# Fused attention and mixture-of-experts block: first routing weights spread by TensorE, 36 units held in high and low parts

### Which function is being tuned?

```python
x = x + conv(_ln_c(x), ...)      # attention over C in 8 heads, averaged over T, with a gate from two small layers
t = _to_tokens(x)                # (B, T*F, C)
u = _ln_t(t)                     # normalised over C
w = softmax(mean(u, axis=0) @ Wr + br)                 # (token, 8 experts), the same for every b
h = relu(bn(einsum('bfd,edh->bfeh', u, W1) + b1))      # layer 1
h = relu(bn(einsum('bfeh,ehk->bfek', h, W2) + b2))     # layer 2
y = einsum('bfeh,ehd->bfed', h, Wo) + bo               # layer 3
t = t + einsum('bfed,fe->bfd', y, w)
```

### What does the change do?

- After the softmax, eight transposes on TensorE bring the weights to 72 rows of PSUM in three groups (`route_parts`); ScalarE writes their high part and VectorE the low part of the middle group to `route_T`. Four products with a column that is a one in two rows spread the weights of experts 0 to 3, first half, over the 128 partitions (`spread`), and ScalarE copies them to `w_buf`. The other 12 of the 16 spreading loads stay; the load of `route_T` from DRAM goes.
- 36 units are held instead of 32 (`STORE`); the four new ones, 32 to 35, are the first in layer 3. All held units are taken in three fp32r products; the low part of those at odd places is made by VectorE, of those at even places by GpSimd. There are 3 buffers for the high parts, not 2.
- Layer 2 alternates between two PSUM banks from unit 22 on, before from unit 32 on.
- `bo` no longer comes as a float32 product, copied to SBUF and added to x by GpSimd; one fp32r product of 72 rows adds it to each of the eight sums in PSUM.
- The scaling of W2 moves from ScalarE to GpSimd, a second Newton step of the first batch moves to VectorE, and the last k_T copies of the first batch move from ScalarE to VectorE.
- `PLAN` is new for all engines: 85 products with zeros are in it, 76 before, and layer 3 begins at step 249 of TensorE, at 230 before. A part of it is shown.

```diff
 UPB = E * HALVES
-STORE = 32
+STORE = 36
 OUT_SLOTS = 3
-STORED_SLOTS = 2
+STORED_SLOTS = 3
+
+WHOLE = 0
+SECOND_BANK = 22
 SPANS = 2
...
+GROUPS = 3
+BO_ROWS = (GROUPS - 1) * HD + E
+LOW_HIGH, HIGH_LOW = slice(HD, HD + E), slice(2 * HD, 2 * HD + E)
+
+SPREAD = 4
+
 ADDED = ((0, 0), (2, 0), (0, 1), (2, 1), (1, 0), (3, 0), (1, 1), (3, 1))
-SUMMED = (0, 2, 1, 3)
-
-ON_VECTOR = PIECES_OF[CPB - 1] - 1
+
+ON_VECTOR = (PIECES_OF[CPB - 1] - 2, PIECES_OF[CPB - 1] - 1)
...
+STORED = tuple(range(2 * UPB, STORE)) + tuple(range(2 * UPB))
+EXTRA = STORE - 2 * UPB
+
+FIRST_OVER = 24
...
 
 TABLE = {"column_of": HD, "ident": P, "centre": P, "prm": 5 * 2 * E, "bq": FH, "se1": R, "wr": HD, "br": E, "se2": C}
...
-        xn_late = [[sb(f"xn_{kind}{b}", [C, N], F32R) for b in range(1, B)] for kind in ("hi", "lo")]
+        xn_late = [[sb(f"xn_{kind}{b}", [C, N], F32R) for b in range(2, B)] for kind in ("hi", "lo")]
...
-        bo = sb("bo_sb", [E, C])
+        bo_raw = sb("bo_raw", [BO_ROWS, C])
+        bo = sb("bo_parts", [BO_ROWS, C], F32R)
+        route_pad = sb("route_pad", [P, TQ, GROUPS * HD])
+        column_r = sb("column_r", [P, HD], F32R)
+        route_T = sb("route_T", [BO_ROWS, N], F32R)
...
+        xn_second = [sb(f"xn_{kind}1", [C, N], F32R) for kind in ("hi", "lo")]
...
         def bank2(u):
 
-            return 2 if u < STORE or u % 2 == 0 else 0
+            return 2 if u < SECOND_BANK or u % 2 == 0 else 0
...
         def acc(b, j):
 
-            return ps[:, (3 if b < STORE // UPB else 5) + j]
+            return ps[:, (3 if b < 2 else 5) + j]
...
         def logits_ps(b):
 
-            bank = tok_ps[:, 0] if b < B - 1 else ps[:, 0]
+            bank = tok_ps[:, 0] if b < B - 1 else att_ps[:, 0]
             return bank[:, 0:GROUP], bank[:, GROUP:2 * GROUP]
...
+        def whole(n):
+
+            return n < WHOLE and n % 2 == 1
+
+        def parted(n):
+
+            return sum(1 for v in range(n + 1) if not whole(v))
+
         def columns(j):
             return slice(j * BANK, (j + 1) * BANK)
+
+        def k_first(b):
+
+            return HG // 2 if b else HG - 1
...
-        K_FIRST = HG // 2
-        Q_COPIES = FH + HG - K_FIRST
...
+                sp.wait_ge(zeroed, 3)
+                for rows in (slice(0, E), HIGH_LOW, LOW_HIGH):
+                    sp.dma_start(bo_raw[rows], bo_in).then_inc(bo_loaded, 16)
...
                 for j in range(HALVES):
-                    for e in range(E):
+                    for e in range(0 if j else SPREAD, E):
                         sp.dma_start(w_buf[:, e, columns(j)], route_rows[e, columns(j)].unsqueeze(0).to_broadcast([P, BANK])
                                      ).then_inc(route_loaded[j][e], 16)
-                        if e == 0 and j == 0:
-                            sp.wait_ge(attn_ready, B)
-                            sp.dma_start(route_T[:], route_rows[:]).then_inc(route_T_loaded, 16)
...
                 pool.memset(zeros[:], 0.0).then_inc(zeroed, 1)
+                link(pool.memset(bo_raw[:], 0.0))
+                pool.memset(route_pad[:], 0.0).then_inc(padded, 1)
...
+                    if s == "scale_second":
+                        pool.wait_ge(prm_ready, 1)
+                        pool.wait_ge(w_T_loaded[W2], 16)
+                        es = slice(b * E // 2, (b + 1) * E // 2)
+                        pool.tensor_tensor(w_T[W2][:, es], w_T[W2][:, es], scale_all[:, NORM2][:, es].unsqueeze(2).to_broadcast(
+                            [P, E // 2, P]), ALU.mult).then_inc(w2_scaled, 1)
...
-                        bb, e, j = place(b)
+                        a = STORED[b]
+                        bb, e, j = place(a)
                         pool.wait_ge(route_loaded[j][e], 16)
-                        pool.wait_ge(h2_ready, b + 1)
-                        pool.tensor_tensor(h2[b][:], h2[b][:], w_buf[:, e, columns(j)], ALU.mult).then_inc(stored_weighed, 1)
+                        pool.wait_ge(h2_ready, a + 1)
+                        pool.tensor_tensor(h2[a][:], h2[a][:], w_buf[:, e, columns(j)], ALU.mult).then_inc(stored_weighed, 1)
                     if s == "stored_low_even":
-                        a = 2 * b
-                        pool.wait_ge(stored_hi_ready, b + 1)
-                        pool.tensor_tensor(stored_lo[a][:], h2[a][:], stored_hi[:, b % STORED_SLOTS].bitcast(F32),
+                        n = 2 * b
+                        pool.wait_ge(stored_hi_ready, parted(n))
+                        pool.tensor_tensor(stored_lo[STORED[n]][:], h2[STORED[n]][:], stored_hi[:, (parted(n) - 1) % STORED_SLOTS].bitcast(F32),
                                            ALU.subtract).then_inc(stored_lo_even, 1)
-                    if s == "add_bo":
-
-                        if b == 0:
-                            for j in range(HALVES):
-                                pool.wait_ge(bo_sum_ready, j + 1)
-                        bb = SUMMED[b]
-                        pool.tensor_tensor(x1[:, bb], x1[:, bb], bo_sum[:], ALU.add).then_inc(bo_added, 1)
 
             @block.tensor
             def _(pe):
+                def add_bias(b, j):
+                    pe.wait_ge(bo_ready, 1)
+                    pe.wait_ge(route_T_ready, j + 1)
+                    pe.matmul(acc(b, j), bo[:], route_T[:, columns(j)], start=False, stop=False)
+
                 def layer1(u):
                     b, e, j = place(u)
...
-                        pe.wait_ge(logits_added, B)
+                        pe.wait_ge(xm_ready, B)
...
                     pe.matmul(z, w_hi[W2][:, e], h1_hi[:, u % 2], start=True, stop=False)
                     pe.matmul(z, w_lo[W2][:, e], h1_hi[:, u % 2], start=False, stop=False)
                     wait_low(pe, u)
                     pe.matmul(z, w_hi[W2][:, e], h1_lo[:, u % 2], start=False, stop=True).then_inc(z2_full, 1)
 
-                def layer3_stored(a):
+                def layer3_stored(n):
+                    a = STORED[n]
                     b, e, j = place(a)
-                    if e == 0:
+                    if e == 0 and b == 2:
+
+                        pe.wait_ge(xn_lo_ready, HALVES * B)
+                    if e == 0 and b < 2:
 
                         pe.wait_ge(attn_T_ready, B)
                         pe.wait_ge(route_T_copied, 1)
+                        pe.wait_ge(route_T_ready, HALVES)
+                        if b == 0:
+                            for i in range(max(SPREAD - 2, 0), SPREAD):
+                                pe.wait_ge(route_loaded[0][i], 16)
                         wait(pe, out_ready, ADDED.index((b - 1, j)) + 1 if b else 0)
-                    if a == 0:
+                    if n == 0:
 
                         pe.wait_ge(wo_lo_ready, 1)
                     z = acc(b, j)
-                    if a % 2:
-                        pe.wait_ge(stored_weighed, a + 1)
-                        pe.matmul(z, wo_raw[:, e], h2[a][:], start=(e == 0), stop=(e == E - 1)).then_inc(stored_added, 1)
+                    last = closing[b, j] == ("layer3_stored", n)
+                    if last:
+                        add_bias(b, j)
+                    if whole(n):
+                        pe.wait_ge(stored_weighed, n + 1)
+                        pe.matmul(z, wo_raw[:, e], h2[a][:], start=(e == 0), stop=last).then_inc(stored_added, 1)
                     else:
-                        hi = stored_hi[:, a // 2 % STORED_SLOTS]
-                        pe.wait_ge(stored_hi_ready, a // 2 + 1)
+                        hi = stored_hi[:, (parted(n) - 1) % STORED_SLOTS]
+                        pe.wait_ge(stored_hi_ready, parted(n))
                         pe.matmul(z, wo_hi[:, e], hi, start=(e == 0), stop=False)
                         pe.matmul(z, wo_lo[:, e], hi, start=False, stop=False)
-                        pe.wait_ge(stored_lo_even, a // 2 + 1)
-                        pe.matmul(z, wo_hi[:, e], stored_lo[a][:], start=False, stop=(e == E - 1)).then_inc(stored_added, 1)
+                        if a % 2:
+                            pe.wait_ge(stored_lo_odd, (n - WHOLE) // 2 + 1)
+                        else:
+                            pe.wait_ge(stored_lo_even, n // 2 + 1)
+                        pe.matmul(z, wo_hi[:, e], stored_lo[a][:], start=False, stop=last).then_inc(stored_added, 1)
 
                 def layer3(u):
                     b, e, j = place(u)
@@ -719,15 +780,26 @@
                     if u == STORE:
 
                         pe.wait_ge(wo_lo_ready, 1)
-                        pe.wait_ge(bo_sum_ready, HALVES)
-                    if e == 0 and b > STORE // UPB:
+                        pe.wait_ge(xn_lo_ready, HALVES * B)
+                    if u == STORE:
+                        pe.wait_ge(stored_added, 1)
+                    if e == 0 and b == B - 1:
                         pe.wait_ge(out_ready, ADDED.index((b - 1, j)) + 1)
                     z = acc(b, j)
+                    last = closing[b, j] == ("layer3", u)
+                    if last:
```

(199 more changed lines are left out.)

112 lines of the change are left out of this document (43 added, 69 removed), and 30 rows, old and new, of the table PLAN.

### What did one profiled run look like?

One profiled execution on the slowest core, in us unless ns is written; L12 is line 12 of the kernel. 1 busy time (PEld: TensorE's weight loads), 2 busy tenths in 40 slices (PEclk: granted clock), 3 DMA queues, 4 the chain that ended last, 5 costly groups with the idle time before them and its releaser, 6 DMA issues.

```text
span 246.0 us, 4833 instructions; the slowest of 8 cores (242.4 to 246.0 us)
## 1 busy us (share of the span) xinstructions
PE 228.1 (93%) x1595; PEld 173.3 (70%) x1595; DVE 183.5 (75%) x493; ACT 149.7 (61%) x372; POOL 134.2 (55%) x187
## 2 busy tenths in 40 slices
PE   8479989898998999999999968999999999999994
PEld 8478878755776786778767545687777866768773
DVE  0587598999999898998575655787676736739993
ACT  2002897578658879976996883735554534445531
POOL 3146304347635664266225422999898999996000
PEclk9959999999999999999999999799999999999998
DMA  6999998831767845000200019999002010010101
GB/s 176 279 273 301 397 331 260 203 140 31 286 201 213 301 137 208 1 3 0 89 1 1 3 17 106 122 232 219 1 0 85 1 69 19 0 44 0 45 19 67
DMA packets 8048, 30.02 MB, mean 122 GB/s; under 512 B 1032, under 2 KB 1104, under 8 KB 6104
## 3 DMA queue, kind: packets, MB, share of 16 engines
q1 hardware_dynamic: 8024, 29.72, 42.0%
HBM read 27.58 MB, written 2.13 MB: 121 GB/s over the span
## 4 chain that ended last, share of the span: by engine, by line
PE 67%; DVE 15%; DMA 7%; ACT 5%; issue 4%; POOL 1%; SPq 0%; DVEq 0%; POOLq 0%
DVE bn L1039 7%; PE ps L689 6%; PE ps L707 6%; PE ps L668 5%; PE ps L692 5%; PE ps L690 5%; PE ps L759 5%; PE ps L669 4%; PE ps L671 4%; PE ps L730 3%; PE ps L727 3%; PE ps L728 3%; DMA route_T<-route_rows 3%; DMA ring<-x_pos 3%; PE ps L863 3%
## 5 line engine op out<-in xcount | busy, mean ns | idle before, releaser
L1039 DVE BATCH_NORM_STATS2 bn<-ring 128x6 f32<-128x256 f32 x128 | 44.5, 410 | 10.5 <-DMA ring<-x_pos 10.5
L640 POOL TENSOR_TENSOR h<-h,w_buf 128x512 f32<-128x512 f32 x32 | 40.6, 1300 | 6.9 <-DMA w_buf<-route_rows 6.9
L973 ACT ACTIVATE h_hi<-ps 128x512 fp32r<-128x512 f32 x48 | 28.6, 596 | 20.8 <-PE ps L692 11.2
L1191 DVE SCALAR_TENSOR_TENSOR ps<-ps,prm,w_buf 128x512 f32<-128x512 f32 x32 | 23.6, 757 | 17.8 <-PE ps L692 15.3
L1184 DVE SCALAR_TENSOR_TENSOR h_lo<-ps,h_hi 128x512 fp32r<-128x512 f32 x48 | 32.6, 683 | 4.8 <-ACT h_hi L973 4.6
L634 POOL TENSOR_TENSOR h_lo<-h_raw,h_hi 128x512 fp32r<-128x512 f32 x16 | 20.8, 1297 | 26.5 <-ACT h_hi L971 26.5
L689 PE MATMUL ps<-h_hi,w_hi 128*128 128x512 f32 x64 | 28.9, 451 | 2.1 <-ACT h L981 2.1
L991 ACT ACTIVATE h_hi<-ps 128x512 fp32r<-128x512 f32 x32 | 19.2, 599 | 18.3 <-DVE ps L1191 14.0
L668 PE MATMUL ps<-xn_hi,w_hi 128*128 128x512 f32 x64 | 28.2, 441 | 2.1 <-DVE h_lo L1184 2.0
L981 ACT ACTIVATE h<-ps,prm 128x512 f32<-128x512 f32 x32 | 21.9, 686 | 8.4 <-PE ps L692 8.2
L692 PE MATMUL ps<-h_lo,w_hi 128*128 128x512 f32 x64 | 25.7, 402 | 0.0
(11 more groups left out here) (145 smaller groups left out, 481.4 us busy)
## 6 DMA issues: line engine op xcount, KB each, us to landing
ring<-x_pos SPq DMA_DIRECT2D x15, 1024.0 KB, 8.9
w_buf<-route_rows SPq DMA_DIRECT2D x16, 256.0 KB, 10.8
x<-x_chan SPq DMA_DIRECT2D x4, 512.0 KB, 10.6
x_own<-x_own_in SPq DMA_DIRECT2D x4, 512.0 KB, 11.8
out<-x SPq DMA_DIRECT2D x8, 256.0 KB, 2.1
ring<-x_pos SPq DMA_DIRECT2D x2, 512.0 KB, 14.8
w_T_sb<-w_T SPq DMA_DIRECT2D x2, 512.0 KB, 16.0
wqk_sb<-wqk_T SPq DMA_DIRECT2D x1, 512.0 KB, 18.2
```

The source lines that it names most:

```text
L640: pool.tensor_tensor(h2[b][:], h2[b][:], w_buf[:, e, columns(j)], ALU.mult).then_inc(stored_weighed, 1)
L973: act.activation(h1_hi[:, b % 2], z, ACT.Relu).then_inc(h1_hi_ready, 1)
L1039: op = dve.bn_stats(bn6[:, n % 2, h], chunk_view(k)[:, h].rearrange("p c j -> p (c j)"))
```

### How fast was the old version?

| | before |
|---|---|
| median of 3 runs | 248.52 us (247.02 to 249.53) |
| profiled execution, its own time | 247.76 us |
| span of its slowest core (of 8: 242.4 to 246.0) | 246.0 us |
| TensorE matmuls busy | 228.1 us (93%) |
| VectorE busy | 183.5 us (75%) |
| ScalarE busy | 149.7 us (61%) |
| GpSimd busy | 134.2 us (55%) |
| chain that ended last | PE 67%, DVE 15%, DMA 7%, ACT 5%, issue 4% |

### What was expected?

The prediction took TensorE to set the end, by its passes and clock. 248.5 - 0.7 (passes, net) - 3 (wait for routing weights) - 1 (small stalls) = about 244; it predicted 244.0 us, between 240.5 and 249.0.

### Did it help?

Run time went down by 1.2%.

The changed kernel takes 245.58 us (median of 4 runs, 245.35 to 245.85), the kernel before 248.47 us beside it. The ratio is 0.9878, with a 95% interval from 0.9844 to 0.9912: 1.2% faster, about 2.9 us, where 4.5 us were forecast. The profiled execution's slowest core has a span of 243.6 us, 246.0 before. In some executions the cores of one die run at a lower clock and take some per cent longer; the ratios and the spans of cores given here leave those out.

The account below looks back on a forecast made before the run.

Parts of the forecast that it names:

- TensorE sets the end, and passes count: From 155 us on TensorE is always busy; sixteen held units as three products of 0.23 us, not 0.86, gain 2.6 us.
- New passes of 1.9 us: On TensorE, four spreading products (0.9 us) and eight transposes (about 1 us) are added: 1.9 us lost.
- The bo products: On TensorE, the bo product of 1.98 us goes and eight passes of 0.23 us (1.9 us) come: nothing gained.
- 1.5 us of idle time and 1.5 us of clock back behind the routing weights: At layer 3's start, no wait for the route_T load: about 1.5 us of TensorE idle time and 1.5 us of clock.
- About 1 us of small stalls from the second bank: Before layer 3, a second bank for layer 2 from unit 22 on saves about 1 us of small stalls.
- GpSimd from 148 to 220 us: GpSimd's 36 weighings and 18 low parts take 70 us, from near 148 to near 220, ahead of TensorE's end.
- The forecast of the way to a slower kernel: Held units pass GpSimd, ScalarE and a third engine; if GpSimd or the early order lags, TensorE stalls: about 252 us.
- the slower case: The whole kernel slower by over 1%, at about 252 us; chance 0.11.
- the likeliest one: The whole kernel faster by over 1%, with 244.0 us predicted; chance 0.64.

### Why was the prediction right in direction and too large in size?

The main cause of the measured gain of 2.9 us is that the slow cores lose less around the arrival of the first routing weights, in an order in which TensorE also stands still less before it. On the slowest core TensorE was idle for 6.2 us from 60 to 155 us before and for 2.5 us after, and 5 us at a granted clock of 0.66 (1.7 us lost) are gone.

The eight cores show which part of this counts. In the kernel before, GpSimd began to weigh held units at 146.4 to 147.6 us on four cores (spans 242.4 to 243.2 us) and at 150.9 to 152.6 us on the four others (244.7 to 246.0 us), and the granted clock fell between 145 and 160 us on four cores, the two slowest among them. In the changed kernel it began at 149.6 to 151.4 us on all eight (241.7 to 243.6 us), and the clock fell there on none. The stalls from 60 to 145 us went on every core (idle 4.3 to 5.0 us before, 1.6 to 1.7 after), but on the cores whose weights had come early, the new work of TensorE and its waits for GpSimd use that up. So the fastest core gained next to nothing (241.3 to 241.7 us in four executions, 241.3 to 242.8 us in 25 of the kernel before), and the slowest, which is the kernel's time, gained all of it (243.5 to 244.1 us against 245.0 to 247.7 us).

The new order does this, and the second layer 2 bank and the spreading of the first routing weights by TensorE make that order possible. With the bank alone taken back from the changed kernel (and two activations of ScalarE moved slightly, as this needs) it took 266.7 us, with the spreading alone taken back 254.7 us, while the bank alone put into the old kernel gave nothing (ratio 1.0026). The cheaper passes are not a cause: with the odd held units as one float32 product again the changed kernel took 245.2 us, the same. The new order alone, without the parts that carry it, can't be timed, and the spreading was not tried in the old order; their shares are shown by the traces and by what fails without them, not by a run of their own.

Point by point:

- **TensorE sets the end, and passes count.** The 16 float32 products of 0.86 us as three of 0.23 us were to gain 2.6 us. That gain was given back: the parts for these products come from VectorE passes with two operands in SBUF, which alternate with GpSimd's. This is the step that failed: the prediction gave VectorE's 18 new passes 0.6 to 0.7 us and GpSimd's 54 passes 1.3 us, and said that VectorE had room and that GpSimd would end ahead of TensorE. They took 1.13 us and 1.41 to 1.43 us, GpSimd 75.6 us in all instead of 70. With VectorE's pass cut to 8 columns, which leaves the low part of these units out of the result but keeps TensorE's passes, GpSimd's mean fell from 1411 to 1297 ns, TensorE had no idle time from 160 to 220 us (1.44 us before that cut, 1.12 us of it in one wait for a low part of GpSimd), and the time fell from 245.6 to 242.7 us. TensorE's busy time fell too, with the same passes, from 228.0 to 227.0 us in the mean of the eight cores, so a part of the loss had stood in busy time, not in idle time. The full VectorE pass, its blocking included, thus costs 1.8 us (by the ratios) to 2.9 us (by the medians), which covers the 1.6 us between forecast and result. The cut also frees VectorE itself (189.2 us busy instead of 195.9), and the run does not part the two. What speaks for GpSimd's being held up is that GpSimd was busy for 6 us less (136.7 instead of 143.0), and that the only waits listed for TensorE's products from 155 us on in the changed kernel, on every core, are for GpSimd's low part, none for VectorE. The Trainium skill, on its page "SBUF — State Buffer", section "Who interferes with whom", says that a VectorE instruction with two SBUF inputs contends with a GpSimd instruction that reads SBUF, that the port pair they share is an exclusive lock, and that whoever issues first has it for the whole instruction while the other is fully blocked. The trace agrees: the 8-column pass took 153 to 1286 ns, and 1.29 us is GpSimd's pass.
- **New passes of 1.9 us.** The eight transposes took 1.0 us as estimated. The four spreading products took 1.9 us busy, not 0.9, and had 0.8 us of idle time before them, nearly all that is left from 145 to 155 us: most of it is waiting for the low part of the weights and for ScalarE to empty a bank. The bo products stayed even, 2.0 us before and 1.9 us after. This term was 1.0 us too small, the idle time not counted.
- **1.5 us of idle time and 1.5 us of clock back behind the routing weights.** From 145 to 155 us the idle time fell from 1.68 to 0.81 us, and 0.33 us came new in the next 5 us; the clock stayed at full, which gives 1.7 us back. The sum, 2.2 us, is less than the 3 us forecast. But the mechanism was not the load of the bo rows: with everything of bo left out of the old kernel the ratio was 0.9997 and the clock fell to 0.66 all the same. What held TensorE was the first weight load itself, through the layer 2 bank of a unit that had to be weighed: with bo left out TensorE waited 1.46 us for that bank. The rows that this term was read from are the slowest core's; on three of the eight cores the clock had not fallen and only 0.7 us had been idle from 145 to 155 us.
- **About 1 us of small stalls from the second bank.** From 60 to 145 us the idle time fell by 2.9 us, from 4.55 to 1.64 us. The bank alone gives none of it in the old order; it is what the new order stands on. That this term came out 1.9 us larger than forecast made up for part of what the others fell short by, and that is luck.
- **GpSimd from 148 to 220 us.** The routing weights' transpose came at 147.3 us instead of 142.4, as more layer 1 and 2 products stand before the router; so GpSimd began at 151.4 us, not near 148, and its last low part began at 232.4 us, not near 220; TensorE ends at 240.3 us.
- **The forecast of the way to a slower kernel** (GpSimd, nearly full, starves TensorE) named the real loss, but gave it to the slower case alone and nothing of it to the likeliest one.

The 85 products with zeros, 76 before, were no term of the forecast. In TensorE's busy time on the slowest core the terms add up roughly: 2.6 us of passes and 1.7 us of clock less, 2.9 us of transposes and spreading and 1.6 us of products with zeros (24.7 to 26.3 us, in the first 60 us) more, is +0.2 us; measured +0.4 us. So the 2.4 us of the span are idle time: 17.9 us before, 15.1 after.

### What carries over to other kernels?

Passes that TensorE saves by having an operand split are only saved if the engines that split it do not hold each other up, whatever their busy shares say: price a VectorE pass with two SBUF operands beside GpSimd's passes as the two in turn. Before crediting the removal of a wait, ask what the next product would have waited for; taking bo out of the old kernel left 1.46 us of waiting for the same loads. A part that gives nothing alone (the second bank) may be what a better order needs, so judge it with the order. And where the metric is the slowest core, read the other cores before pricing a wait: here three of the eight cores had no such loss, and the fastest core gained next to nothing.

### What did the runs show of the hardware?

The profile records the blocked time of a VectorE or GpSimd pass as busy, not as idle: 8 columns of a two-operand pass have a median of 784 ns beside a busy GpSimd and 153 ns at the least. VectorE passes with one operand in PSUM and one in SBUF show nothing of it: 683 ns for 128x512 in the changed kernel as in the one before. In the changed kernel with one layer 2 bank, the 25 us from 120 to 145 us, with TensorE idle for a fifth of them, had a granted clock of 0.73, and the kernel was 21 us longer than the changed one though the waits of that one cause add up to 12.7 us. In one execution of the kernel before, GpSimd could start on weights loaded from DRAM at 146.4 us on one core and at 152.6 us on another.
